# P times V of two key tiles one behind the other, in place of one key tile at a time

## The diff under test

`plan()` takes two units off the queue of av steps where it took one, once the exponentials of both are done in its model. The two av steps then stand next to each other in the order. The instructions, their semaphores, the buffers and all modelled costs stay as they are; every other step is placed by the same greedy rule around the pairs. Every block has an even number of units. The blank lines at the head of the file go too, which moves all line numbers by 22.

```diff
-        if avq and avq[0] in exp_at:
+        if avq and avq[0] in exp_at and avq[1] in exp_at:
             g, b, j = avq[0]
-            cand.append((max(exp_at[avq[0]], psA_free if j == 0 else 0.0), 2, "av", 0))
+            cand.append((max(exp_at[avq[0]], exp_at[avq[1]], psA_free if j == 0 else 0.0), 2, "av", 0))
...
         elif kind == "av":
-            g, b, j = avq.pop(0)
-            w = BW - max(j - TPB * b, 0) * P
-            t += 4 * w / 2400 + 0.08
-            steps.append(("av", g, b, j))
-            av_at[unit_no(g, b, j)] = t + 0.1
+            for _ in range(2):
+                g, b, j = avq.pop(0)
+                w = BW - max(j - TPB * b, 0) * P
+                t += 4 * w / 2400 + 0.08
+                steps.append(("av", g, b, j))
+                av_at[unit_no(g, b, j)] = t + 0.1
             if j == TPB * (b + 1) - 1:
                 steps.append(("avout", g, b))
                 act = max(act, t + TO_READER) + 0.5
```

## What the kernel has to compute

```python
Q, K, V = (split_heads(Xn @ W + b) for W, b in ((Wq, bq), (Wk, bk), (Wv, bv)))
scores = einsum('bhqd,bhkd->bhqk', Q, K) / sqrt(16)      # S = 2048, 16 heads
scores = where(causal, scores, -inf)
AV = einsum('bhqk,bhkd->bhqd', softmax(scores), V)
x = x + AV @ Wo + bo
# then: x = x + down(hadamard(silu(gate(x)) * up(x))), inner width 1024
```

## Where the time went without the edit

| what | value |
|---|---|
| median of 3 runs (lowest, highest) | 689.8 us (688.7, 692.36) |
| span of the profiled execution | 687.5 us |
| TensorE (PE) busy | 650.8 us, 95% of the span |
| VectorE (DVE) busy | 483.5 us, 70%; of it row maxima (L883) 340.1 us in 560 instructions |
| ScalarE (ACT) busy | 384.4 us, 56%; of it the exponential (L772) 271.0 us in 320 |
| TensorE, scores for the maxima (L1155) | 184.4 us busy, 832 matmuls |
| TensorE, scores for the exponential (L1170) | 164.5 us busy, 640 matmuls |
| TensorE, P times V (L1188) | 149.8 us busy, 1280 records |
| chain of waits, by engine | PE 81%, ACT 6%, DVE 5%, DMA 4% |

### Profiler output for the unedited kernel

One profiled execution on the slowest core, in us unless ns is written; L12 is line 12 of the kernel. 1 busy time (PEld: TensorE's weight loads), 2 busy tenths in 40 slices (PEclk: granted clock), 3 DMA queues, 4 the chain that ended last, 5 costly groups with the idle time before them and its releaser, 6 DMA issues.

```text
span 687.5 us, 11115 instructions
## 1 busy us (share of the span) xinstructions
PE 650.8 (95%) x4145; PEld 340.8 (50%) x4145; DVE 483.5 (70%) x884; ACT 384.4 (56%) x513; POOL 119.4 (17%) x196
## 2 busy tenths in 40 slices
PE   1989999999999989999999999999999899999997
PEld 1877443334334324433433333444342588888886
DVE  5777889999899858898998898984431384434343
ACT  3575445464666556665766666577779743333331
POOL 4544142402003101102110102023020200000000
PEclk9999999899999989999999999999999999999999
DMA  6767149100005900000870000400000000000000
GB/s 217 253 194 221 47 55 116 16 1 2 2 2 64 118 4 2 2 2 1 97 89 2 1 1 3 138 1 2 1 2 1 1 0 1 31 1 31 0 31 31
DMA packets 24407, 30.64 MB, mean 45 GB/s; under 512 B 2924, under 2 KB 21776, under 8 KB 24360
## 3 DMA queue, kind: packets, MB, share of 16 engines
q1 hardware_dynamic: 24360, 30.01, 21.2%
HBM read 21.32 MB, written 8.39 MB: 43 GB/s over the span
## 4 chain that ended last, share of the span: by engine, by line
PE 81%; ACT 6%; DVE 5%; DMA 4%; SPq 2%; issue 1%; POOL 0%; DVEq 0%; ACTq 0%
PE psA L1188 17%; PE psS L1155 16%; PE psT L1059 15%; PE psT L1170 15%; ACT PR L772 4%; DMA QA<-mrows 3%; PE psA L1223 3%; PE psS L1223 3%; DVE pmax L883 3%; PE psS L1059 3%; PE psS L1153 2%; PE psT L1110 1%; PE psT L1112 1%; PE psS L1252 1%; PE psA L1059 1%
## 5 line engine op out<-in xcount | busy, mean ns | idle before, releaser
L883 DVE TENSOR_REDUCE pmax<-psS 128x1 f32<-128x512 f32 (+3 forms) x560 | 340.1, 668 | 44.0 <-PE psS L1155 41.7
L772 ACT ACTIVATE PR<-psT 128x1024 f32<-128x1024 f32 (+3 forms) x320 | 271.0, 896 | 151.2 <-PE psT L1170 150.3
L1155 PE MATMUL psS<-KA,QA 96*128 96x512 bf16 (+2 forms) x832 | 184.4, 311 | 2.5 <-DVE pmax L883 1.5
L1170 PE MATMUL psT<-QA,KA 99*128 99x512 bf16 (+3 forms) x640 | 164.5, 352 | 8.1 <-DMA QA<-mrows 4.3
L1188 PE MATMUL psA<-PR,VG 128*32 128x512 f32 (+3 forms) x1280 | 149.8, 542 | 0.1
L1155 PEld LDWEIGHTS psS<-KA,QA 96*128 96x128 bf16 x832 | 65.6, 98 | 128.5 <-DVE pmax L883 84.1
L1170 PEld LDWEIGHTS psT<-QA,KA 99*128 99x128 bf16 x640 | 56.2, 99 | 81.9 <-ACT PR L772 30.4
L642 POOL TENSOR_SCALAR_AFFINE_SELECT PR<-PR 128x512 f32<-128x512 f32 x64 | 41.0, 640 | 200.3 <-ACT PR L772 198.3
L986 DVE SCALAR_TENSOR_TENSOR hf<-psT,cols,sg 128x512 f32<-128x512 f32 x32 | 24.0, 749 | 50.6 <-ACT sg L741 50.6
L741 ACT ACTIVATE sg<-psT,cols 128x512 f32<-128x512 f32 x32 | 22.0, 687 | 53.8 <-PE psT L1059 53.8
L1059 PE MATMUL psT<-X2h,UGh 128*128 (+1 forms) x128 | 50.5, 395 | 1.2 <-DVE UGl L977 1.2
(11 more groups left out here) (136 smaller groups left out, 675.4 us busy)
## 6 DMA issues: line engine op xcount, KB each, us to landing
scr<-parts SPq DMA_DIRECT2D x16, 384.0 KB, 3.1
QA<-scr SPq DMA_DIRECT2D x18, 256.0 KB, 13.6
KA<-scr SPq DMA_DIRECT2D x18, 256.0 KB, 15.7
xin<-L_attn_X SPq DMA_DIRECT2D x4, 512.0 KB, 5.8
X<-L_attn_X SPq DMA_DIRECT2D x1, 2048.0 KB, 7.9
out<-yst SPq DMA_DIRECT2D x4, 512.0 KB, 2.8
QA<-scr SPq DMA_DIRECT2D x24, 64.0 KB, 2.9
KA<-scr SPq DMA_DIRECT2D x24, 64.0 KB, 2.9
```

The lines of the kernel that those rows point to most:

```text
L772: nc.scalar.activation(PR[:, u % PRING, h:h + EH, off:BW], psT[:, slot:slot + EH, off:BW], ACT.Exp, scale=float(DH) ** -0.5).then_inc(t_re ...
L883: nc.vector.tensor_reduce(pmax[:, (i // TPB) % 2, i % TPB, heads[0]:heads[-1] + 1, slot], psS[:, S_BANK[S_NO[s]], 0:len(heads) * width] .r ...
L1155: last = nc.tensor.matmul(bank[:, m * width:(m + 1) * width], QA[0:ROWS, g % 2, h, i * P:(i + 1) * P], KA[0:ROWS, g % 2, h, k0:k0 + width] ...
L1170: last = nc.tensor.matmul(psT[:, T_NO[s] % TRING * EH + m, off:BW], KA[0:ROWS + MROWS, g % 2, h + m, j * P:(j + 1) * P], QA[0:ROWS + MROWS ...
```

## On the chip

Slower: a run takes 2.3% more time than it did.

The changed kernel is slower, by 2.3%: 705.85 us as the median of 4 runs (703.25 to 708.79), against 689.42 us (688.7 to 692.36). The ratio is 1.0226, 95% interval 1.0174 to 1.0277. The profiled execution has a span of 706.7 us.

What follows compares the result with a forecast made beforehand. TensorE was taken to bound the kernel until VectorE fills: 60 pairs at 0.22 us give 13 us, less 3 to 4 us to VectorE, plus 1 us from the last group, 10 to 11 us off: 679 us, range 671 to 689.

Steps and rivals of the forecast that it cites:

- TensorE sets the time: Between 300 and 350 us TensorE is busy without a gap, VectorE 45.03 of 50 us, ScalarE 32.08.
- a pair saves about 0.22 us: Two adjacent P times V steps save one switch from and to scores; 80 pairs, about 17 us if all counts.
- just bridge: Three psS banks and two psT slots last their readers about a pair's 1.86 us; 3 to 4 us lost to VectorE.
- in the last head group less than half of the saving survives: Last head group: ScalarE and TensorE closer, 38.35 and 48.03 of 50 us; 1 us gained there.
- The way to the other side: VectorE dry 0.3 us per pair, 24 us against 17 saved, near 697 us; slower by over 0.5%: chance 0.08.

## Review

### Why the prediction was wrong

The forecast was 679 us, and 705.85 us was measured, against 689.42 us before. The main cause of the slowdown: between two pairs TensorE has little but score steps left, which can run no faster than ScalarE and VectorE give back the two slots of psT and the three banks of psS, and TensorE's waits grew by 28 us (21.2 to 49.3 us between the first scores for an exponential and the last P times V), against 16 us that the pairs saved. With both readers cut to half their columns the same change added 9 us of waits and gained 5 us (680.2 to 675.04 us); with them whole it lost 16 us.

- That TensorE sets the time, and that what leaves its stream shortens the kernel until another engine fills: half right. VectorE did not fill; its share between 300 and 350 us fell from 45.03 to 40.84 us of 50. No other engine filled. What had kept TensorE busy before was that P times V, which needs no bank of the score rings, stood between score steps and let the readers catch up: by the starts of its matmuls TensorE waited 0.1 us between 300 and 350 us before, and 3.8 us after.
- That a pair saves about 0.22 us, 17 us in all: right. P times V with the entry into it fell from 153.2 to 137.2 us. With the first P times V of each pair moved back to the second in the old order it fell by 17.5 us, and the kernel still took 716.71 us, in part because ScalarE then waited for places in the ring of P as well.
- That the three psS banks and the two psT slots "just bridge" the 1.86 us of a pair, "with short gaps", that this costs 3 to 4 us, and that ScalarE's slots cost nothing ahead of the last head group: this is the step that failed. TensorE's waits grew by 28 us. The bridge was too short in the first place, as the buffers were not full when a pair began. At the pair of 299.98 us VectorE had 0.8 us of work left and ScalarE 1.1 us, at the next (305.65 us) 1.1 and 1.2 us, where three banks and two slots had been counted as about 1.8 us each. And only the pair itself was looked at, not the stretch behind it. There TensorE refilled three banks and two slots in 1.5 us (0.66 and 0.87 us). Then it stood behind readers that need 0.62 us for each reduction (four in 2.48 us) and 0.94 us for each exponential (four in 3.77 us), while its own steps cost it 0.22 and 0.44 us. The next pair cannot come sooner, as the exponentials of its two units have to be done: most often four exponential steps lie between two pairs in the order (in 37 of 78 places, six in 18). The share of gaps in a mean over 50 us did not show this; the order of steps within 6 us does.
- That in the last head group less than half of the saving survives: wrong in the same way. The last P times V started at 557.7 us in place of 538.1, and the scores for the maxima reached to 507.5 us in place of 461.9 us, into the last group.
- The way to the other side that the forecast named, VectorE dry for 0.3 us in each pair and 697 us in all, had the mechanism of a starved reader, with a chance of 8%. It missed the larger half, ScalarE's slots. Of the added waits 19.5 us stand ahead of scores for the exponential and 7.9 us ahead of scores for the maxima, and with the exponentials alone made short the kernel took 691.84 us, with the maxima alone made short 698.49 us, the latter in good part by a higher granted clock (the scores lost 1.7 us in stretches at 1.2 GHz, against 11.1).
- What the forecast did not treat at all was that the planner replans. Its own simulated clock, with unchanged costs, says it without a chip:

```
plan() before:  ends at 448.6 us, idle 31.5 us (ahead of exp 6.5, ahead of max 10.9)
plan() after:   ends at 486.6 us, idle 69.1 us (ahead of exp 27.3, ahead of max 25.8)
```

That is 38 us more. It counts no saved switch, as it charges 0.08 us to each P times V in both; less the 16 us of switches it would be 22 us, near the 19.4 us between the two traces. Nor is it the ring of P: with 8 units in it in place of 4 the planner's clock after still ends at 485.7 us. How the planner waits for the second exponential matters little by itself: with that rule alone and the steps one at a time the kernel took 695.14 us against 690.09.

The Trainium skill, "Perfetto Trace Analysis", section "Optimization Strategy", says that the same bubble repeating on the engine that should be saturated can mean too little SBUF or PSUM for the next tile. The trace agrees: the gaps of 0.03 to 0.36 us beyond a matmul's own time come back between pairs in the changed kernel, and with only half the columns of each buffer read all waits fell from 49.3 to 24.3 us.

What stays open: the granted clock was at 1.2 GHz for longer in the profiled execution after (scores took 11.1 us more by it, 5.5 before). Whether the longer waits bring that on was not tried; at a mean clock about equal to that before the loss is still 14 us. Nor was it tried to put the scores for the exponential first behind a pair. In the changed kernel three score matmuls for the maxima go first, 0.66 us in which ScalarE already stands idle.

### What to carry to other kernels

Here the work that needs none of the contended buffers is what let their readers catch up. Putting two such steps together saves the switch between them (here 0.2 us), but it leaves a longer stretch in which nearly every step needs a buffer back, and there the matmuls went at the readers' pace. Before batching, add up the stretch between two batches: the readers' time for the steps in it, less what the buffers hold ahead, against TensorE's own time; where a planner orders the work, run it on both versions and compare where its clock ends. Count a buffer as full at the start of a batch only where the trace shows it full. And read TensorE from start to start: the changed kernel was drawn busy for 48.99 of 50 us between 300 and 350 us, with 3.8 us of waits in it.

### What the runs showed of the hardware

Eight float32 records of P times V (32 columns of weights, four heads side by side) cost 0.93 us each in a run of 16 and 0.99 to 1.00 us standing alone, and the step into them from bfloat16 scores another 0.09 to 0.10 us. The 160 units stood in 156 runs before and in 79 after, and the 16.0 us saved come to 0.21 us for each of the 77 that went.

A bfloat16 score matmul of 512 columns took 0.22 us from start to start wherever no buffer was missing, although the records draw it 0.38 us long. The Trainium skill, "TensorE: Matmul & The Clock Gate", section "Back-to-back issue gap", gives N / 2.4 + 2.5 ns, about 216 ns for 512 columns, as the gap of a single matmul; the trace agrees (two in 0.43 to 0.44 us). For a stream of weight loads and matmuls, which this is, the same section gives about 131 ns at 512 columns; the trace does not agree, and 0.22 us is what holds here. Because of the drawn length, waits of up to 0.16 us behind each matmul appear as busy time, so the page's idle columns show 8.1 and 16.3 us ahead of the exponential's scores where the starts show 11.7 and 31.2 us.
